# Moving the load of the transposed x behind the second reading of the adjacency blocks

## The edit

The two loads of `xt` leave the third and fourth place of the second reading and stand behind its last block, as the last loads of all. The load that is split into two halves stays the last adjacency block, now third from the end. Slots and TensorE's order are worked out anew by `make_plan` from this order. The amount of data and the arithmetic are the same.

```diff
 EVAC_AT = (LATE_ROW, 3)
-XT_AT = 2
 CH = G // 2
...
     again = [(g, c) for g in AGAIN_ROWS for c in range(g + BAND[g] + 1, G)]
-    again[XT_AT:XT_AT] = [None, None]
+    again += [None, None]
     half = 0
     for t, gc in enumerate(again):
         step = new_step("again" if gc else "xt", *(gc or (None, None)), t)
...
-    steps[-1]["load"]["split"] = G
+    steps[-3]["load"]["split"] = G
     return steps
```

## What the kernel has to compute

```python
h = maximum(layernorm(x, axis=-1), 0)          # x: (8192, 64)
A = adj; A[i, i] += 1                          # adj: (8192, 8192), 268 MB
d = rsqrt(A.sum(axis=1))
X = h @ W + b
o = (d[:, None] * A * d[None, :]) @ X
o = (o - o.mean(0)) * rsqrt(o.var(0) + 1e-5) * gamma + beta
return x + leaky_relu(o, 0.01)
```

## Baseline

| | |
|---|---|
| median of 3 runs | 817.09 us (816.4 to 819.33) |
| the profiled execution | 817.73 us, span 815.9 us |
| TensorE matmuls (PE) | 604.1 us, 74% of the span |
| VectorE (DVE) | 527.1 us, 65% |
| ScalarE (ACT) | 135.5 us, 17% |
| mean DMA rate | 407 GB/s, HBM read 329.45 MB |
| chain that ended last | issue 32%, PE 25%, DVE 24%, DMA 14% |

### Its profile

How to read it: one execution, slowest core, us unless ns; L and a number is a source line. 1 busy time by engine, 2 the same in 40 slices (tenths; PEclk the granted TensorE clock), 3 DMA queues, 4 the chain that set the end, 5 groups by cost and what they waited for, 6 DMA issues and landing times.

```text
span 815.9 us, 11697 instructions
## 1 busy us (share of the span) xinstructions
PE 604.1 (74%) x4836; PEld 467.6 (57%) x4836; DVE 527.1 (65%) x552; ACT 135.5 (17%) x181; POOL 65.6 (8%) x62
## 2 busy tenths in 40 slices
PE   0344556465656769797778896979898989999893
PEld 0233344253545657585657585858676666788661
DVE  1783874446465869898979889899999950100213
ACT  3704934342322020101010000000000000000102
POOL 0122010000000000100000101010100011111300
PEclk9999566868695959797969696989897989999997
DMA  9999999999999999999999999999999999999994
GB/s 370 422 419 420 421 420 420 422 418 420 403 423 414 420 412 415 412 417 415 419 391 422 371 415 367 414 415 408 420 420 421 418 419 421 420 419 422 420 419 164
DMA packets 50564, 332.31 MB, mean 407 GB/s; under 512 B 5456, under 2 KB 5712, under 8 KB 14416
## 3 DMA queue, kind: packets, MB, share of 16 engines
q1 hardware_dynamic: 50224, 331.37, 98.7%
q10 hardware_dynamic: 288, 0.20, 0.1%
HBM read 329.45 MB, written 2.10 MB: 406 GB/s over the span
## 4 chain that ended last, share of the span: by engine, by line
issue 32%; PE 25%; DVE 24%; DMA 14%; POOL 3%; ACT 1%; DVEq 0%; ACTq 0%; POOLq 0%; SPq 0%
PE acc L518 23%; DVE racc L670 19%; DMA tiles<-adjt_dram 13%; POOL tiles L467 2%; DMA tiles<-consts_dram 1%; PE dps L536 1%; POOL dinv L471 1%; DVE rs L682 1%; PE dps L545 1%; POOL y L475 1%; DVE tiles L710 1%; DVE tiles L701 1%; DVE tiles L703 0%; DVE rs L677 0%; PE acc L563 0%
## 5 line engine op out<-in xcount | busy, mean ns | idle before, releaser
L518 PE MATMUL acc<-tiles,y 128*64 128x256 f32 x4096 | 491.7, 400 | 40.9 <-POOL y L475 20.6
L670 DVE TENSOR_TENSOR racc<-racc,tiles 128x1024 f32<-128x1024 f32 x340 | 418.0, 1229 | 58.2 <-DMA tiles<-adjt_dram 37.5
L518 PEld LDWEIGHTS acc<-tiles,y 128*64 128x64 f32 x4096 | 356.3, 145 | 156.8 <-issue 49.5
L627 ACT ACTIVATE tiles<-tiles 128x2048 f32<-128x2048 f32 (+3 forms) x68 | 105.5, 1553 | 246.2 <-DMA tiles<-adj_dram 246.2
L530 PE MATMUL dps<-cst,tiles 128*128 128x1 f32 x256 | 49.9, 325 | 74.7 <-DMA tiles<-adjt_dram 74.7
L530 PEld LDWEIGHTS dps<-cst,tiles 128*128 128x128 f32 x256 | 48.8, 293 | 81.4 <-DMA tiles<-adjt_dram 81.4
L730 DVE TENSOR_TENSOR tiles<-acc,rs 128x256 f32<-128x256 f32 x16 | 6.7, 417 | 111.7 <-PE acc L518 111.7
L471 POOL TENSOR_TENSOR dinv<-deg,power 128x4 f32<-128x4 f32 x16 | 20.7, 1296 | 546.7 <-DVE deg L691 352.0
L536 PE MATMUL dps<-cst,rs 128*128 128x1 f32 x128 | 29.8, 354 | 26.5 <-DVE rs L682 26.5
L665 DVE TENSOR_TENSOR racc<-tiles 128x1024 f32<-128x1024 f32 x16 | 19.6, 1227 | 40.2 <-DMA tiles<-adjt_dram 39.6
L536 PEld LDWEIGHTS dps<-cst,rs 128*128 128x128 f32 x128 | 28.5, 328 | 27.7 <-DVE rs L682 27.7
(11 more groups left out here) (41 smaller groups left out, 150.2 us busy)
## 6 DMA issues: line engine op xcount, KB each, us to landing
tiles<-adjt_dram SPq DMA_DIRECT2D x239, 1024.0 KB, 15.5
tiles<-adj_dram SPq DMA_DIRECT2D x45, 1024.0 KB, 17.7
tiles<-adjt_dram SPq DMA_DIRECT2D x34, 512.0 KB, 16.0
tiles<-adj_dram SPq DMA_DIRECT2D x12, 768.0 KB, 15.1
tiles<-xn_dram SPq DMA_DIRECT2D x1, 2048.0 KB, 8.1
tiles<-xt_dram SPq DMA_DIRECT2D x2, 1024.0 KB, 17.6
out_dram<-tiles SPq DMA_DIRECT2D x4, 256.0 KB, 2.6
out_dram<-tiles SPq DMA_DIRECT2D x2, 512.0 KB, 2.7
```

The lines of the kernel that those rows point to most:

```text
L518: mm = nc.tensor.matmul(row[F * h:F * (h + 1), :], y[:, RB * u["c"] + k, :], tile(ld)[:, k, HALF * h:HALF * (h + 1)], start=opens and k == ...
L627: last = nc.scalar.activation(piece(ld)[:, r], piece(ld)[:, r], ACT.Copy, accum_out=farpart[:, g % 2, k + r, at:at + 1])
L670: nc.vector.tensor_tensor(racc[:], racc[:], tile(ld)[:, 2 * a:2 * a + 2], ALU.add).then_inc(summed, 1)
```

## Forecast, written ahead of the run

The prediction took DMA to set only the last five products, TensorE's backlog the earlier ones. Of 5.0 us of queue time freed, TensorE could use 2.1 us, 2.9 us becoming backlog: 815.0 us, range 812.8 to 817.4 us.

## On the chip

| | before | after |
|---|---|---|
| median, 22 runs each | 818.46 us (815.63 to 822.2) | 814.88 us (812.38 to 820.92) |
| profiled execution | 817.73 us, span 815.9 us | 820.92 us, span 819.1 us |

A forecast was written before the change was run, and what follows sets the result against it.

The forecast's parts named there:

- The size, 2.1 us out of 5.0: End of second reading: blocks land up to 5.0 us earlier, but the last product starts at 799.07 instead of 801.21 us.
- the last five products as set by DMA: From 791.55 us in the second reading, every product waits for its block, at a pitch of 2.5 us.
- the other 2.9 us: Second reading: the rest of the load queue's gain turns into backlog that TensorE does not shorten.
- The tail: Closing stages only move forward; x halves land by 801 us, first wanted near 805.1 us, so additions are not held up.
- The slots: Second reading: slots should not bind more than now, as x no longer keeps two of them.
- The named risk: Recomputed TensorE order brings row closings together near the end: two losses of 2.4 us against 2.1 us gained, 819.8 us.
- the gap that it hoped to lose: A gap like that in the crowded row closings around 765 us; if the new order loses it, time nears 812.6 us.

## Looking back

### Why the prediction was right, and where it missed

**The main cause.** In the second reading the load queue ran without a pause, at about 420 GB/s, and the two early loads of x, 2.1 MB, held every later block back by an estimated 5.0 us (their bytes at that rate). TensorE felt this only at the last blocks: up to some 25 us before the end it had landed blocks left to multiply, at 1.77 us each, while a new block took 2.5 us to arrive; then four products in a row waited for their blocks. With x behind the last block these waits are gone, and from the start of the last row's degree matmuls to the end the kernel took 149.8 instead of 152.0 us, 2.2 us less. The proof of the place: with the loads moved just ahead of the last six blocks that stretch took 151.9 us, and the ratio of the times to before was 1.0008 (0.9988 to 1.0027), so nothing was gained.

**The size, 2.1 us out of 5.0.** The prediction let the last product start after four products at TensorE's own pace and the matmuls between them that spread the degrees (0.44 us), and came to 2.1 us; the traces show 2.2 us. The prediction read the last five products as set by DMA; only four of them waited, and the last followed the fourth without a wait. The sum isn't touched by that, since it ends at the start of the last product. The prediction held that the other 2.9 us would become backlog that TensorE can't shorten. That is so: moving only one half of x, 2.5 us of the queue, also gave 149.8 us, and with about 7 us of TensorE's work left out the same move of both halves gave 5.4 us (152.5 to 147.1; one profile each, in a measure in which kernels held by DMA differ by up to 0.6 us). So at the end the limit is DMA before and TensorE after.

**The tail.** That the x loads would land in time behind the last block held: the addition of x starts after a wait of 0.98 us for ScalarE both before and after, and the x loads land about 4 us ahead of it.

**The slots.** The prediction said only that slots would not bind more than before; the queue ran at 422 GB/s after the change and at 423 before in the same stretch of closings. Giving back x's two slots is also not what helps: in the kernel whose x loads stand ahead of the last six blocks they were given back for nearly the whole reading, for no gain.

**The named risk had no ground.** The prediction's way to a slower time was that the recomputed plan brings row closings together near the end. TensorE's order came out the same in all six programs, so neither that loss nor the gap that it hoped to lose could come about: in the crowded stretch of closings TensorE was busy for 7.63 of 10 us before and after. That could have been read from the code: the plan lets products become ready by landing times and by the features of their column, and the move shifts landings only while older blocks wait.

**The size in the medians.** The time of 814.88 us is close to the forecast of 815.0, but that closeness is partly luck, since before, with more runs, has a median of 818.46 instead of 817.09 us. The measured gain of 0.4% (0.26 to 0.53%) has its middle about 1 us above the 2.2 us of the traces and its lower end at them. Whether anything beyond 2.2 us is real is not shown; the one pair of traces can't tell it, and up to the cut at the last row's degree matmuls the two programs work on the same loads in the same order. The kernel with one half of x moved, which shares the 149.8 us of the stretch, gained 0.29% in its ten runs (0.09 to 0.5%), about 2.4 us, which speaks for a middle nearer to 2.2.

**Rate and order of the loads.** The Trainium skill, "HBM Reference", Specifications (TRN2), gives about 425 GB/s for a core that streams alone; the trace agrees, with 423 GB/s before and 422 after in the stretch of closings of the second reading. The Trainium skill, "DMA: Bandwidth & Descriptors", Rules for kernel authors, advises to issue a DMA early and to wait on it late, since the fixed setup cost then overlaps. Here issuing the loads of x early cost 2.2 us, as the queue was full and each early byte pushed a later one that was needed sooner; the measurement decides.

### What to carry to other kernels

In a load queue that never pauses, data needed last belongs behind the last load that other work waits for, if it still lands before it is wanted (here about 4 us ahead); moving it only most of the way there is worth nothing as long as the consumer has a backlog. Before pricing such a move by bytes, find where the consumer catches up with the queue: from there the gain is the smaller of the queue time freed and what the consumer's own pace gives back, here 2.1 of 5.0 us. Once the consumer sets the end, further relief of the queue gives nothing, and the next gain lies in its own work.

### What the runs showed of the hardware that was not expected

In the six profiles most of the spread between executions lies ahead of the stretch that was changed. There the last row's closing degrees began between 661.99 and 669.29 us, 7.3 us apart, though nothing in the order of TensorE's work ahead of them was changed. Behind that point the two kernels whose end is set by TensorE agree within 0.1 us (149.8 us both), and the three held by DMA with x ahead of the last blocks within 0.6 us (151.9 to 152.5). A time cut at such a point showed a 2.2 us effect in single profiles, where 22 runs each gave 2.1 to 4.3 us.
